# Ternary weights on ScalarE and a reordered FFN preparation in a one-block vision tower

### What is the reference?

```python
h = edge_map(x)                                    # grey, two 3x3 convolutions, sum of |.| / 2: (16, 256, 256)
z = layernorm(layernorm(h)) * gamma + beta         # over the last axis, 256 channels
h = h + causal_conv(z, K) + D * z                  # one filter of 256 taps per channel, along the rows
n = layernorm(h)
def act_quant(x):                                  # one scale per token
    s = 127.0 / clip(max(abs(x), axis=-1), 1e-5)
    return clip(round(x * s), -128, 127) / s
def weight_quant(w):                               # one scale per matrix, values -1, 0, 1
    s = 1.0 / clip(mean(abs(w)), 1e-5)
    return clip(round(w * s), -1, 1) / s
bit = lambda x, w: act_quant(x) @ weight_quant(w).T
h = h + bit(silu(bit(n, w_gate)) * bit(n, w_up), w_down)   # 256 -> 1024 -> 256
```

### Which lines change?

In the convolution, ScalarE rounds each matrix (scale and magic number) and takes the sign of what is left after the magic number is subtracted, in place of VectorE's two passes; VectorE keeps the small operations on the scales. The bias is added by 32 channels at a time. Weight transposes are issued earlier among the Toeplitz loads. In the FFN the quantization scale of a token is taken from the centred value, so that it doesn't need the inverse deviation; that enters only the output scales, which GpSimd computes. ScalarE centres the tiles, except the first four, which VectorE prepares by itself. The preparation runs further ahead, the up product has two pairs of PSUM banks and the gate one, the sums of w_down are formed after the third FFN step, four buffers hold the scaled down product, and the last four tiles have PSUM banks of their own and are added by VectorE.

```diff
     NG_A = len(GROUPS)
-    FIRST = 2
+    FIRST = 4
+    LAST_BANKS = (6, 0, 1, 7)
+    LAST = len(LAST_BANKS)
+    YR = 4
...
     LAG = 5
-    PIECES = (4, 4, 0, 0, 2, 2, 3, 0)
-    PIECES_0 = (6, 6, 4, 4, 0, 0, 7, 0)
+    PIECES_0 = (4, 4, 3, 4, 0, 2, 3, 4)
+    PIECES_1 = (4, 0, 0, 1, 1, 3, 3, 3)
+    PIECES = (2, 0, 0, 1, 1, 3, 3, 3)
+    CENTRE_0 = {1: (4, 8), 4: (8, 12), 5: (12, 16)}
...
-                if i == TS + 5:
-                    weight_transposed(0)
+                if i in (TS + 4, TS + 8):
+                    weight_transposed((i - TS) // 4 - 1)
                 load_toeplitz(i)
-            for i in (1, 2):
-                weight_transposed(i)
+            weight_transposed(2)
...
-            def add_bias(g):
-                ch = slice(CG * g, CG * g + CG)
+            def add_bias(i):
+                ch = slice(UC * i, UC * i + UC)
                 for s in range(S2):
                     t = slice(B * s, B * s + B)
-                    pool.tensor_tensor(h[:, t, ch], h[:, t, ch], bias[:, s:s + 1, ch].broadcast_to((P, B, CG)), op=ALU.add).then_inc(s_hb, 1)
-            for g in range(NG):
-                if g % 2 == 0:
-                    state_sum(g // 2)
-                add_bias(g)
-            def centre(r, i):
-                first = r == 0 and i < FIRST
-                if first:
-                    pool.wait_ge(s_mom0, 4)
-                elif i == 0 or (r == 0 and i == FIRST):
-                    pool.wait_ge(s_mean, r + 1)
-                n = GT * r + i
-                if r >= 2:
-                    pool.wait_ge(s_xq, n - 2 * GT + 2)
-                mean = fmv[:, i:i + 2].rearrange("p (i w) -> p i w", w=1).broadcast_to((P, 2, H))
-                pool.tensor_tensor(cen_slots(r, i, 2), h[:, n:n + 2, :], mean, op=ALU.subtract).then_inc(s_cen0 if first else s_cen, 1)
+                    pool.tensor_tensor(h[:, t, ch], h[:, t, ch], bias[:, s:s + 1, ch].broadcast_to((P, B, UC)), op=ALU.add).then_inc(s_hb, 1)
+            for i in range(UB):
+                state_sum(i)
+                add_bias(i)
...
+            def group_scales(r):
+                cols = slice(FIRST if r == 0 else 0, GT)
+                tiles = slice(GT * r + cols.start, GT * (r + 1))
+                pool.wait_ge(s_xsc, r + 1)
+                y, an = fr[:, 1, cols], fr[:, 3, cols]
+                tt(an, fam[:, cols], y, ALU.mult)
+                ts(an, an, CLIP, None, ALU.max)
+                pool.tensor_scalar(gsc[:, 0, tiles], an, wq[:, 0:1], None, op0=ALU.mult).then_inc(s_gsc, 1)
+                pool.tensor_scalar(gsc[:, 1, tiles], an, wq[:, 1:2], None, op0=ALU.mult).then_inc(s_gsc, 1)
+                pool.tensor_scalar(gsc[:, 2, tiles], an, wq[:, 1:2], QMAX / CLIP, op0=ALU.mult, op1=ALU.mult).then_inc(s_gsc, 1)
+                pool.wait_ge(s_gsc, 3 * (r + 1))
...
-            centre(0, 0)
+                pool.tensor_tensor(h[:, n, :], h[:, n, :], ysb[:, n % YR, :], op=ALU.add).then_inc(s_out, 1)
             deviations(0)
-            for i in range(FIRST, GT, 2):
-                centre(0, i)
-            for n in range(NT + LAG + 1):
+            for n in range(NT + 1):
                 if n > LAG:
                     add_down(n - LAG - 1)
                 r, c = divmod(n, GT)
+                if r == 0 and c == 3:
+                    group_scales(0)
                 if r < NT // GT - 1:
-                    if c == (2 if r else 4):
+                    if c == (1 if r else 4):
                         deviations(r + 1)
-                    for i in ({3: (0, 2), 4: (4, 6)} if r else {5: (0, 2, 4, 6)}).get(c, ()):
-                        centre(r + 1, i)
-                if 2 <= n <= NT and n % 2 == 0:
+                    if c == 7:
+                        group_scales(r + 1)
+                if n == NT - 1:
+                    quantize(n - 1)
+                if n == NT:
+                    down_scales(n - 2)
+                elif n >= 2 and n % 2 == 0:
                     quantize(n - 2)
                     quantize(n - 1)
                     down_scales(n - 2)
+            for n in range(NT - LAG, NT - LAST):
+                add_down(n)
...
-            def ternary_end(i):
-                act.wait_ge(s_clip, i + 1)
-                nc.scalar.activation(tern[i], raw[i], ACT.Copy, bias=-MAGIC).then_inc(s_tern, 1)
+            def weight_round(i):
+                act.wait_ge(s_winv, i + 1)
+                nc.scalar.activation(raw[i], raw[i], ACT.Copy, bias=MAGIC, scale=winv[:, i:i + 1]).then_inc(s_round, 1)
+            def weight_sign(i):
+                if i == 0:
+                    act.wait_ge(s_ones, 4)
+                act.wait_ge(s_round, i + 1)
+                nc.scalar.activation(tern[i], raw[i], ACT.Sign, bias=unmagic[:, :]).then_inc(s_tern, 1)
             for g in range(NG):
                 if g in (0, 4, 8):
                     weight_sum(g // 4)
                 evict(g)
-                if g in (3, 8, 12):
-                    ternary_end((3, 8, 12).index(g))
-            act.wait_ge(s_wds, 1)
-            nc.scalar.activation(wd_sum[:, :], bank[0][:, 0:H], ACT.Copy).then_inc(s_wdsum, 1)
+                if g in (2, 6, 10):
+                    weight_round(g // 4)
+                if g in (3, 7, 11):
+                    weight_sign(g // 4)
...
             def silu(r, c):
                 n = GT * r + c
                 act.wait_ge(s_gate, n + 1)
+                if not from_start(r, c, 1):
+                    act.wait_ge(s_gsc0, 1)
+                elif c % GT == 0 or (c == FIRST and not from_start(r, c, FIRST + 1)):
+                    act.wait_ge(s_gsc, 3 * (r + c // GT) + 3)
                 if from_start(r, c, 2):
                     act.wait_ge(s_prod, n - 1)
-                nc.scalar.activation(gate[:, c % 2].rearrange("p (j n) -> p j n", j=2), psum[:, 4 * (c % 2):4 * (c % 2) + 2, :], ACT.Silu,
+                nc.scalar.activation(gate[:, c % 2].rearrange("p (j n) -> p j n", j=2), psum[:, 0:2, :], ACT.Silu,
                                      scale=gsc[:, 0, bass.ds(n, 1)]).then_inc(s_silu, 1)
             def y_scale(r, c):
                 n = GT * r + c
                 act.wait_ge(s_y, n + 1)
                 act.wait_ge(s_ysc, n + 1)
-                if from_start(r, c, 2):
-                    act.wait_ge(s_out, n - 1)
-                nc.scalar.activation(ysb[:, c % 2, :], bank[6][:, 0:H], ACT.Copy, scale=ysc[:, c % GT:c % GT + 1]).then_inc(s_ysb, 1)
-            def step(r, c, tiles_left=True):
+                if from_start(r, c, YR):
+                    act.wait_ge(s_out, n - YR + 1)
+                nc.scalar.activation(ysb[:, c % YR, :], bank[6][:, 0:H], ACT.Copy, scale=ysc[:, c % GT:c % GT + 1]).then_inc(s_ysb, 1)
+            def down_sums():
+                act.wait_ge(s_wds, 1)
+                nc.scalar.activation(wd_sum[:, :], bank[6][:, 0:H], ACT.Copy).then_inc(s_wdsum, 1)
+            def centre(r, first, stop):
+                ready = r + first // GT + 1
+                act.wait_ge(s_mean, ready)
+                if from_start(r, first, 2 * GT):
+                    act.wait_ge(s_xq, GT * r + stop - 2 * GT)
+                for i in range(first, stop):
+                    nc.scalar.activation(cen_slots(r + i // GT, i % GT, 1), h[:, bass.ds(GT * r + i, 1), :], ACT.Identity,
+                                         bias=nmean[:, i % GT:i % GT + 1]).then_inc(s_cen, 1)
+            def step(r, c, tiles_left=True, centred=None):
...
+                step(0, c, True, CENTRE_0.get(c))
+                if c == 2:
+                    down_sums()
...
+            def down_sums():
+                pe.wait_ge(s_wT[2], 16)
+                pe.wait_ge(s_ones, 4)
+                pe.wait_ge(s_cadd, NG)
+                for o in range(IC):
+                    last = T.matmul(bank[6][:, 0:H], one16[:, 0, :], wdT[:, o, :], start=(o == 0), stop=(o == IC - 1))
+                last.then_inc(s_wds, 1)
...
-                for w, b0, freed, done, slots in ((wgT, 4 * (c % 2), s_silu, s_gate, 2), (wuT, 2, s_prod, s_up, 1)):
+                for w, b0, freed, done, slots in ((wgT, 0, s_silu, s_gate, 1), (wuT, 2 + 2 * (c % 2), s_prod, s_up, 2)):
...
+                last_tile = n - (NT - LAST) if isinstance(n, int) and n > NT - LAST else 0
+                if not from_start(r, c, 1):
+                    pe.wait_ge(s_wdsum, 1)
+                elif last_tile == LAST - 1:
+                    pe.wait_ge(s_xTs, NT)
+                elif last_tile:
+                    pe.wait_ge(s_silu, NT)
+                else:
                     pe.wait_ge(s_ysb, n)
-                else:
-                    pe.wait_ge(s_cadd, NG)
-                T.matmul(bank[6][:, 0:H], one16[:, 1, :], wd_sum[:, :], start=True, stop=False)
+                dst = bank[LAST_BANKS[last_tile]][:, 0:H]
+                T.matmul(dst, one16[:, 1, :], wd_sum[:, :], start=True, stop=False)
                 for o in range(IC):
...
-            def ternary(i):
```

(133 more changed lines are left out.)

110 lines of the change are left out of this document (54 added, 56 removed).

### What does the profiler show before the change?

The page is one execution under the profiler, slowest core; times in us unless marked ns, Lnnn a source line. Parts: engine busy times, 40 slices in busy tenths (PEclk is TensorE's granted clock), DMA queues, the critical chain, the costliest instruction groups (busy, mean ns, idle before and its releaser), DMA issues.

```text
span 345.4 us, 5561 instructions
## 1 busy us (share of the span) xinstructions
PE 241.3 (70%) x1840; PEld 136.3 (39%) x1840; DVE 264.7 (77%) x516; ACT 161.0 (47%) x260; POOL 205.9 (60%) x303
## 2 busy tenths in 40 slices
PE   0099795399953349927998617584796887899954
PEld 0044342144420017724877502242453454465632
DVE  3774999889779953993889494796895995998940
ACT  4415216268696442014550432462574574587721
POOL 3785312227344479951998017179389778967672
PEclk9999999699997559976999876699898999699995
DMA  5919707569908607947990300033344473466664
GB/s 176 275 26 332 218 15 264 181 169 222 223 0 200 226 2 162 218 81 164 217 199 5 61 0 2 0 62 62 63 91 92 93 156 73 93 134 126 149 137 137
DMA packets 80550, 44.07 MB, mean 128 GB/s; under 512 B 44937, under 2 KB 80137, under 8 KB 80523
## 3 DMA queue, kind: packets, MB, share of 16 engines
q1 hardware_dynamic: 80196, 43.74, 53.6%
q10 hardware_dynamic: 330, 0.03, 0.1%
HBM read 29.31 MB, written 4.49 MB: 98 GB/s over the span
## 4 chain that ended last, share of the span: by engine, by line
DVE 31%; POOL 25%; PE 16%; issue 14%; SPq 7%; ACT 4%; DMA 2%; POOLq 0%; ACTq 0%; DVEq 0%
POOL toe L678 10%; POOL h L691 6%; PE psum L987 4%; PE psum L907 4%; POOL fr L500 4%; POOL img L645 3%; DVE raw L1132 3%; SPq L380 3%; DVE st L1290 2%; PE psum L1001 2%; DVE gray_b L1273 2%; DVE img L1132 2%; DVE gray_b L1276 2%; DVE h L1281 2%; PE psum L997 2%
## 5 line engine op out<-in xcount | busy, mean ns | idle before, releaser
L907 PE MATMUL psum<-mixed,bparts 128*128 128x512 f16 x288 | 67.1, 394 | 20.2 <-POOL mixed L566 19.6
L678 POOL TENSOR_SCALAR toe<-toe,ptm 128x1024 f16<-128x1024 f32 x32 | 35.9, 1120 | 26.0 <-DVE ptm L1495 23.9
L907 PEld LDWEIGHTS psum<-mixed,bparts 128*128 128x128 f16 x288 | 28.4, 100 | 57.1 <-issue 23.0
L1481 DVE TENSOR_TENSOR toe<-psum,raw 128x1024 f32<-128x1024 f32 x32 | 39.1, 1221 | 8.6 <-PE psum L1044 4.3
L1044 PE MATMUL psum<-wuT,mixed 128*128 128x512 bf16 x128 | 36.4, 411 | 10.9 <-DVE toe L1481 10.8
L566 POOL TENSOR_TENSOR mixed<-gray_b,mixed 128x512 f16<-128x512 f32 x16 | 18.2, 1138 | 41.7 <-ACT mixed L749 41.6
L858 ACT ACTIVATE raw<-psum,gsc 128x1024 f32<-128x1024 f32 x32 | 35.6, 1112 | 12.2 <-PE psum L1044 12.2
L1485 DVE TENSOR_REDUCE ptm<-toe 128x1 f32<-128x1024 f32 x32 | 38.9, 1215 | 0.7
L1044 PE MATMUL psum<-wgT,mixed 128*128 128x512 bf16 x128 | 37.0, 416 | 2.9 <-ACT mixed L850 2.8
L1057 PE MATMUL psum<-wdT,toe 128*128 128x256 f16 x256 | 36.6, 291 | 0.0
L627 POOL TENSOR_TENSOR h<-h,bias 128x256 f32<-128x256 f32 x32 | 33.5, 1102 | 0.0
(11 more groups left out here) (215 smaller groups left out, 505.0 us busy)
## 6 DMA issues: line engine op xcount, KB each, us to landing
img<-in_x_dram SPq DMA_DIRECT2D x16, 768.0 KB, 6.3
toe<-filters SPq DMA_DIRECT2D x14, 512.0 KB, 6.1
out_dram<-h SPq DMA_DIRECT2D x32, 128.0 KB, 2.0
toe<-filters SPq DMA_DIRECT2D x14, 256.0 KB, 7.0
raw<-in_L_ffn_w_gate_dram SPq DMA_DIRECT2D x1, 1024.0 KB, 11.9
gray_b<-filters SPq DMA_DIRECT2D x2, 512.0 KB, 6.1
img<-in_L_ffn_w_up_dram SPq DMA_DIRECT2D x1, 1024.0 KB, 9.9
img<-in_L_ffn_w_down_dram SPq DMA_DIRECT2D x1, 1024.0 KB, 11.8
```

Source lines behind the costliest of these rows:

```text
L678: pool.tensor_scalar(pq[:, n % QR, :], prod[:, n % PR, :], ptm[:, 2, n % TR:n % TR + 1], HMAGIC, op0=ALU.mult, op1=ALU.add).then_inc(s_pq, 1)
L907: last = T.matmul(dst, bparts[:, bp, 3 * o + dx, :], gparts[:, u % PS, gp, :, dx:dx + H], start=(dx + i == 0), stop=(dx + i == 4))
L1481: V.tensor_tensor(prod[:, n % PR].rearrange("p (j n) -> p j n", j=2), psum[:, 2:4, :], gate[:, n % 2].rearrange("p (j n) -> p j n", j=2), ...
```

### How fast was the old version?

| what | value |
|---|---|
| time, median of 3 runs (lowest to highest) | 349.0 us (347.69 to 350.11) |
| the profiled execution: its time, its span | 347.15 us, 345.4 us |
| busy, whole span: TensorE matmul | 241.3 us (70%) |
| busy: VectorE | 264.7 us (77%) |
| busy: ScalarE | 161.0 us (47%) |
| busy: GpSimd | 205.9 us (60%) |
| the chain that ended last, by engine | DVE 31%, POOL 25%, PE 16%, issue 14% |
| mean granted TensorE clock | 0.877 |

### Did it help?

New time over old: 0.9345, so faster.

The changed kernel takes 325.78 us (median of 4 runs, 324.74 to 326.77), the kernel before beside it 348.35 us; the ratio is 0.9345 with a 95% interval of 0.9294 to 0.9395.

A forecast was written before the change was run, and what follows sets the result against it. TensorE paces the convolution except during VectorE's ternary passes; VectorE paces the FFN up to its last round. 9 + 11 + 3 + 2 - 1 = 24 us off 349.0 gives 325 us, range 313 to 336.

The forecast's parts named there:

- VectorE's ternary passes: Convolution: VectorE in a ternary pass can't add finished groups, so PSUM isn't freed; moving the passes to ScalarE returns 9 us in all.
- Earlier Toeplitz loads and other small things: Convolution: beyond about 5 and 3 us of TensorE's idle time, some of the rest returns through earlier Toeplitz loads; 9 us in all.
- Centring on ScalarE, scales without the deviation and the second up pair: FFN: together return about 11 of VectorE's 19.8 us of waits, 8.6 before the product and 11.2 before the token maximum.
- GpSimd's output scales: FFN: computing the output scales on GpSimd takes some 3 us more of work off VectorE.
- ScalarE's centring: FFN: about 14 us more work on ScalarE, an engine with room, costs perhaps 1 us.
- The end: End of the kernel: the shorter end with its own banks gains 2 us, an estimate.
- The strongest way to the other side: ScalarE: Sign and Identity force some 12 table changes there and back, around 30 us; about 355 us. Slower by over 1%: 0.05.

### Why was the prediction right?

The forecast was 325 us, in a range of 313 to 336; the time is 325.78 us. Its sum was 24 us; the medians differ by 22.6, and the profiled spans by 22.0. The main cause of the measured gain is that VectorE no longer stands for GpSimd, in two places: in the convolution its passes over the weights stood while GpSimd worked, and in the FFN its token maximum waited 11.2 us for tiles that GpSimd centred. Putting GpSimd's centring back alone costs 8.6 us (334.42 us); putting the convolution part back alone costs 3.4 us (329.19 us). The FFN's opening counts as well: with only two tiles prepared by VectorE alone, and the next six ahead of the second product, the kernel took 334.42 us too. Such costs don't add up; from the last convolution add to the last maximum the FFN gained 10.6 us in all.

- *VectorE's ternary passes hold up the convolution, and 9 us come back with them on ScalarE.* Right in place and size: the stretch fell by 8.4 us, and with that part alone, on the kernel before, by 7.9 us (85.0 to 77.1; the kernel took 339.45 us). What the forecast didn't say is why one pass took 10.8 us and another of the same shape 1.23: it stood still while GpSimd ran instruction after instruction, and ended 1.08 us after GpSimd fell idle. With GpSimd's bias adds cut to a sixteenth the passes took 12.1 us in all in place of 24.3, the stretch 75.8 us, and the kernel 340.18 us. The size of the loss is partly chance: in the changed kernel with VectorE's passes put back the same instructions happened to take 15.6 us. That is why the two halves, worth some 7.7 and 18.6 us alone by their ratios, give 22.8 together and not 26.
- *Earlier Toeplitz loads and other small things make up part of the 9 us.* No run took them alone. What ate into the gain is ScalarE's own queue: two passes in a row stood 5.3 us ahead of an eviction. With the passes spread out the convolution stretch fell by another 3.5 us and the kernel took 321.53 us; in a second kernel with the same spread passes, and a changed opening of the FFN that won nothing, it was 1.4 us and 323.40 us.
- *Centring on ScalarE, scales without the deviation and the second up pair give back 11 of 19.8 us of waits.* VectorE's idle time from the last convolution add to its last maximum fell from 22.2 to 13.4 us, so 8.8. The credit was put on three edits, and the runs put most of it on one: the wait for centred tiles went from 11.2 us to nothing, and with GpSimd's centring put back it was 14.6 us. The second up pair was worth nothing; without it the kernel took 324.87 us, because TensorE's wait for that bank was off the path. Scales without the deviation were undone in no run. The first quantization of the FFN came 2.5 us earlier after the last convolution add (6.6 to 4.1 us), but SiLU needs the output scale, which still needs the deviation, and waited 3.2 us for it; the first product came 1.5 us earlier.
- *GpSimd's output scales take 3 us of work off VectorE.* Right in size, but not net: VectorE's operations on the scales took 8.1 us before and 5.2 after, 2.9 less. Its busy time over the same stretch fell only from 110.6 to 108.8 us, by 1.8, as it now centres the first four tiles itself (1.2 us).
- *ScalarE's centring, about 14 us of work, costs perhaps 1.* Under-sized, as far as waits show: it took 12.1 us, and VectorE's product waited 9.3 us for ScalarE where it had waited 4.2, and 2.6 with GpSimd's centring put back. The 13.4 us of idle time hold this cost; what it is in the time no run shows.
- *The end gains 2 us through its own banks.* Under-sized, and the banks are not the cause: with one bank the end was as short. It gained 4.5 us (13.3 to 8.8). With the last two tiles scaled as a pair and quantized by GpSimd 2.5 of them were lost again: 2.33 us for the pair on GpSimd against 0.75 for the last tile on VectorE, and a TensorE whose granted clock was 1.00 until it had stood 2.50 us and 0.60 and less behind that (1.85 us for products that took 1.04). The other 2 us, as VectorE's one add (0.48 us) replaces ScalarE's scaling and GpSimd's add (0.47 and 0.72), are argued and not shown.
- *The strongest way to the other side, function tables changed for Sign and Identity.* It did not come about: the 30 us forecast for it are some 24 loads of 1.28 us, and the trace has one from the convolution on. The Trainium skill, ScalarE: Activation LUTs, section "Table sets: the hidden batching unit", says that cheap functions, copy and identity among them, are in every set; the trace agrees, with that one load. For Sign, which that sentence doesn't name, the trace alone shows it.

That the sum came out so close is luck in part, as two errors cancelled: 13 us forecast and 10.6 measured in the FFN's opening and rounds, 2 forecast and 4.5 measured at its end. The start of the kernel, which the change hardly touches, was 1.6 us longer in the trace. With the bias adds cut, in a kernel that starts as the one before does, it was 1.3 us longer too, so this is scatter between executions.

### What carries over to other kernels?

Where passes of one shape take 1.23 us here and 10.82 there, the long one is a wait inside the instruction, not work: look at what runs beside the long one, here GpSimd without a gap and, for some 1.5 us, a row of short products on TensorE, before moving it to another engine. Credit a gain to the edit that removes the wait that ends last, and undo the others one at a time; the second up pair took a wait away and moved nothing, and the four banks at the end moved nothing either. When work goes to an idle engine, place it between that engine's urgent instructions one piece at a time: the same passes, spread, were worth another 1.4 to 3.5 us of the convolution.

### What did the runs show of the hardware that was not expected?

ScalarE's passes over 128 x 2048 in SBUF come in two lengths in the changed kernel, 1.9 to 2.0 and 3.3 to 3.6 us, for the same shape; where the passes were spread, two took 4.4 and 4.6 us. Two of them in the changed kernel, on ScalarE, and the busy time of all engines beside each (stretch, its us, busy us (x count) of PE, PEld, DVE, ACT, POOL, granted clock, DMA share, GB/s):

```profile
164.36 2.01 ACT L846 ACTIVATE img<-img,unmagic 128x2048 bf16<-128x2048 f32 x1
...
180.43 3.26 ACT L846 ACTIVATE img<-img,unmagic 128x2048 f16<-128x2048 f32 x1
```

```profile
164.20:166.20 2.00, 1.66 (x10) 0.97 (x10) 0.90 (x2) 2.00 (x2) 0.86 (x1) 1.00 1.13 214
180.10:183.40 3.30, 2.80 (x54) 2.41 (x54) 0.75 (x1) 3.30 (x2) 0.71 (x1) 1.00 0.02 5
```

The short one ran while the DMA moved 214 GB/s and TensorE did ten products; the long one with next to no DMA (5 GB/s) and little of GpSimd and VectorE, beside 54 products, 48 of them TensorE's short near products (128x32 weights, 128x128 moving), which take 1.9 us for a group of 16 channels. So neither the DMA nor a busy GpSimd is needed for the long form.

Other work is stretched in the same way. ScalarE's evictions of 128x512 from PSUM take 0.6 us, and none of these had near products beside it; where the passes were spread, two evictions had 48 of them beside them and took 2.0 and 2.1 us. VectorE's passes over 128 x 2048 took 1.23 us without near products, and 2.7 to 2.8 us with 48 of them and GpSimd idle. The passes of 4.4 and 4.6 us had 80 and 91 of them. In all three cases some 1.5 us are lost for the 48 near products of a group, most of the 1.9 us that these take.

Reading the Toeplitz blocks without a stride left it as it was (3.25 to 3.43 us), and so did another order of the products (3.44 to 3.58 us). That TensorE's near products do it is what all these rows have in common; no run has left them out or shown how they do it, and it stays open.
